# Writing out TensorE's loop over seven query tiles

## The chip, the cores and the metric

The kernel runs on one NeuronCore of one Trainium2 chip. The metric is the device time of one execution in microseconds (us). The kernel before takes 7639.18 us, the median of three runs (7633.58 to 7642.79).

## The reference, cut to what matters

The reference is one block of a vision transformer on a batch of 8 sequences with 4096 tokens of 64 features: a dynamic 3x3 convolution, an attention, and a mixture of experts. The attention is the part that this change touches:

```python
qkv = (x @ w_qkv).reshape(B, N, 3, H, hd).transpose(2, 0, 3, 1, 4)   # H = 8 heads, hd = 8
density = (std + grad) * 0.5
threshold = jnp.mean(density) + 0.5 * jnp.std(density, ddof=1)
high_info = density > threshold
local = jnp.abs(pos[None, :] - pos[:, None]) < LOCAL_WINDOW          # 16
mask = jnp.where(local[None, :, :] | high_info[:, None, :], 0.0, NEG_INF)
attn = softmax(einsum('bhid,bhjd->bhij', q, k) * scale + mask[:, None, :, :])
out = einsum('bhij,bhjd->bhid', attn, v)
return out.transpose(0, 2, 1, 3).reshape(B, N, C) @ w_proj + b_proj
```

Each query attends to the keys of its own neighbourhood and to the keys of high information, whose number depends on the data.

## The kernel before

The kernel runs in stages, one behind the other: the convolution and its norm, the choice of keys, the projection to queries, keys and values, `attend` (some 5300 us of the profile), the router and the experts. Only `attend` is changed.

In `attend` the chosen keys of each sequence have been gathered in front, and `n` is the number of blocks of 256 such keys; it is read from memory for each batch (`Count.batch`, line 798) and is at least 4. The 4096 queries of a batch are cut into 8 tiles (`NQ`) of 512, and each tile is worked in two units `g` = 0 and 1 of four heads each. So there are 8 x 8 x 2 = 128 units.

A unit on TensorE (`unit`, lines 1068 to 1242) has a head, a loop and an end. The head makes the local scores (`local_mask` at line 1004, `local_scores` at line 1010), the first scores against gathered keys (`score`, line 1087), the local values (line 1080), and a first pass of `body`; after it come the sums of the unit before, turned round at line 1052. The loop `pe.Fori(1, n - 2)` at line 1197 runs `body` n - 3 times; a body makes 8 score products, 16 products that look for the next unit's maxima (line 984), and the values (line 1093). The end makes the last scores and values, and the local scores of the unit that follows (`local_first`). ScalarE takes the exponentials of the scores (line 1310, the local ones at line 1298), VectorE the maxima (line 1366), GpSimd copies key and value blocks into place (lines 1491, 1497, 1503), and the SP queue loads the next queries and keys.

Each engine has its own program, and they meet at semaphores. The order of the units is in `schedule`, which ScalarE, VectorE, GpSimd and TensorE all call: a loop over the batches; in it the lead (maxima of the first unit); then a loop over tiles 0 to 6, with both units written out in its body; then tile 7, written out behind the loop, since it has nothing to look ahead to. The tile loop's jump back is taken 6 times in a batch, 48 times in all. In this document a seam is the place where unit 1 of a tile ends and unit 0 of the next begins. There are 48 seams with a jump, and 8 seams, from tile 6 to tile 7, at which the loop runs out and the program goes straight on. Between unit 0 and unit 1 of a tile there is no jump either.

Of the kernel before, what the change touches and what calls it, by code (L numbers as in the profile page):

```python
# [711 lines left out]
def attend(nc, d, keep):  # L712
    G, HG = 2, NH // 2
    Q = 512
    NQ = NTOK // Q
# [19 lines left out]
    with ExitStack() as ctx:  # L735
# [51 lines left out]
        class Count:  # L787
# [13 lines left out]
            def unit(self, U):  # L801
                self.e = self.eng.snap(self.reg_e)
                self.k = self.eng.snap(self.reg_k)
                self.z = self.eng.snap(self.reg_z)
                self.pr = self.eng.snap(self.k * 8 + (U * 4 + PRIME))
                self.pv = self.eng.snap(self.k * 2 + PRIME)
# [7 lines left out]
                self.eng.reg_add(self.reg_k, self.reg_k, self.n)  # L814
                self.eng.reg_add(self.reg_z, self.reg_z, self.n * 6)

        def schedule(eng, count, lead, unit):
            def one(T, g, ahead, ahead2):
                count.unit(T * G + g)
                unit(T, g, ahead, ahead2)  # L820
                count.unit_done(ahead, ahead2)

            with eng.Fori(0, B) as b:
                count.batch(b)
                lead(b)
                count.lead_done()
                with eng.Fori(0, NQ - 1) as q:
                    for g in range(G):
                        one(b * NQ + q, g, True, True)
                one(b * NQ + (NQ - 1), 0, True, False)  # L830
                one(b * NQ + (NQ - 1), 1, False, False)

# [125 lines left out]
        def _(pe):  # L958
            mm = nc.tensor.matmul
            count = Count(pe)  # L960
# [285 lines left out]
            for h in range(HG):  # L1246
                last = mm(ps_o[32 * h:32 * h + 32, :], part128[:, :], ot[:, :], start=True, stop=True)
            last.then_inc(s_o0, 1)
            schedule(pe, count, lead, unit)
            e = pe.snap(count.reg_e)  # L1250
            pe.wait_ge(s_ot, PRIME + UNITS + 1)
            pe.wait_ge(s_mr, e + (PRIME - 1))
# [10 lines left out]
        def _(act):  # L1263
# [71 lines left out]

            act.wait_ge(s_o0, PRIME + 1)
            schedule(act, count, lead, unit)
            k = act.snap(count.reg_k)
            sums_out(UNITS, act.snap(k * 2 + PRIME))
# [3 lines left out]
        def _(dve):  # L1343
# [78 lines left out]
            def unit(T, g, ahead, ahead2):  # L1422
# [29 lines left out]
                if ahead2:  # L1452
                    for j in range(2):
                        maxima_windows(e + (n * 4 - 2), j)
                    for m in range(4):
                        maxima_block(e + (n * 4 + m), 0, m, m % 2)

            schedule(dve, count, lead, unit)
            e = dve.snap(count.reg_e)
            normalise(UNITS, B * NQ, 0, e)  # L1460
# [544 lines left out]
```

## Time and profile before

| | us |
|---|---|
| median of three runs | 7639.18 (7633.58 to 7642.79) |
| the profiled execution, its own time | 7631.2 |
| its span | 7629.5 |
| TensorE busy with matmuls | 5920.2 (78%) |
| VectorE busy | 4847.6 (64%) |
| ScalarE busy | 4282.4 (56%) |
| GpSimd busy | 2130.2 (28%) |

Busy time is counted over all stages; a matmul's end is modelled, and register, branch and semaphore instructions are not counted as busy.

How the rows further down are read. A row of the costliest groups has line, engine, operation, output<-input, shapes and count, then busy us, mean ns of one, and idle us before it with what ended it. A row of the timeline has the start in us from the span's start, how long the merged instructions took together in us, engine, line, operation, tiles and count, and in brackets the idle time of the engine before them and what ended it; "issue" means that the profile shows nothing that the engine waited for. A row of waits has who waited for whom: us in total, times, longest us; PEld is TensorE's loading of weights. A row of windows has the stretch, its length in us, the busy us and count of PE, PEld, DVE, ACT and POOL in this order, then the granted TensorE clock (1.00 is the full clock), the share of the DMA engines and GB/s. A row of the queues has packets, MB and the share of 16 engines.

### The profile page before, as it was taken

To read this page: it belongs to the slowest core of one execution; us is meant where nothing else is said; L and a number is where in the kernel's file an instruction comes from. 1 tells how busy PE (TensorE), PEld (TensorE's weight loads), DVE (VectorE), ACT (ScalarE), POOL (GpSimd) and SP (SyncE) were. 2 spreads that over 40 slices of the span, in tenths; PEclk is the share of its full clock that TensorE was granted. 3 is DMA by queue.
4 is the path that set the end of the run, shared out by engine and by line. 5 is a ranking of instruction groups with operands and counts; after the bars stand their busy time and mean duration, and the time that the engine had idled before them with its cause. 6 is when DMAs were issued, how large, how long until landed. Compare 5 with 4: busy or idle time off the path is not lost. (4 is left out here: it accounts for less than half of the span.)

```text
span 7629.5 us, 216339 instructions
## 1 busy us (share of the span) xinstructions
PE 5920.2 (78%) x65070; PEld 2773.6 (36%) x65071; DVE 4847.6 (64%) x5231; ACT 4282.4 (56%) x7527; POOL 2130.2 (28%) x5154
## 2 busy tenths in 40 slices
PE   1321979488788888888888888888788888864997
PEld 1221657233333333333333333333333333332554
DVE  5565434477677767775775776777677577744554
ACT  0000545366577767775775676667577766742443
POOL 0002740122222222222222222222222222202888
PEclk6655555688789989898998898889899888976999
DMA  4531977311010101001110110111101011110000
GB/s 82 100 60 39 264 177 162 66 24 25 20 34 20 24 18 32 22 21 32 25 24 21 37 24 21 35 25 24 31 20 24 20 23 24 23 47 12 28 27 28
DMA packets 673628, 335.85 MB, mean 44 GB/s; under 512 B 536840, under 2 KB 611656, under 8 KB 672456
## 3 DMA queue, kind: packets, MB, share of 16 engines
q1 hardware_dynamic: 598984, 300.70, 17.7%
q10 hardware_dynamic: 65792, 16.78, 1.1%
q8 instruction: 556, 9.11, 0.5%
q0 software_dynamic: 8192, 8.40, 0.4%
q14 instruction: 104, 0.85, 0.0%
HBM read 186.35 MB, written 136.85 MB: 42 GB/s over the span
## 5 line engine op out<-in xcount | busy, mean ns | idle before, releaser
L1366 DVE TENSOR_REDUCE a_mx<-a_ps_m 128x1024 f32 (+1 forms) x2752 | 3229.6, 1220 | 1180.6 <-PE a_ps_m L984 1109.2
L1310 ACT ACTIVATE a_probs<-a_ps_s 128x512 f32<-128x512 f32 x5504 | 2972.1, 595 | 870.3 <-PE a_ps_s L1087 800.5
L1093 PE MATMUL a_ps_o<-a_probs,a_vs 128*9 128x256 f32 x22016 | 1778.1, 392 | 11.5 <-ACT a_probs L1310 10.7
L1087 PE MATMUL a_ps_s<-a_qe,a_ks 64*128 64x512 bf16 x5504 | 1312.7, 414 | 201.7 <-ACT a_probs L1298 122.1
L984 PE MATMUL a_ps_m<-a_km,a_qm 64*128 64x256 bf16 x11008 | 1271.4, 299 | 130.9 <-DVE a_mx L1366 92.2
L1497 POOL COPY a_ks<-a_kc 128x256 bf16 x1376 | 550.7, 400 | 2207.4 <-PE a_ps_s L1087 1340.7
L1491 POOL COPY a_km<-a_kc 128x256 bf16 x1392 | 557.0, 400 | 1454.8 <-PE a_ps_m L984 1179.8
L1087 PEld LDWEIGHTS a_ps_s<-a_qe,a_ks 64*128 64x128 bf16 x5504 | 354.5, 95 | 1350.0 <-issue 1014.1
L984 PEld LDWEIGHTS a_ps_m<-a_km,a_qm 64*128 64x128 bf16 x11008 | 549.2, 98 | 535.8 <-issue 356.1
L1093 PEld LDWEIGHTS a_ps_o<-a_probs,a_vs 128*9 128x9 f32 x22016 | 355.2, 89 | 545.4 <-issue 396.2
L1298 ACT ACTIVATE a_probs<-a_ps_s 96x512 f32<-96x512 f32 x512 | 275.8, 588 | 486.2 <-PE a_ps_o L1093 313.1
L1004 PE MATMUL a_ps_s<-a_band_k,a_identb 128*96 128x512 bf16 x512 | 221.8, 446 | 360.2 <-ACT a_qe L1283 136.8
L219 PE MATMUL df<-xn_all,shift 128*128 x128 | 63.4, 659 | 473.2 <-DVE xn_all L294 473.2
L1503 POOL COPY a_vs<-a_vc 128x36 f32 x1376 | 292.8, 213 | 405.8 <-PE a_ps_o L1093 393.9
L1358 DVE TENSOR_REDUCE a_mx<-a_ps_m 128x8 f32<-128x768 f32 x256 | 234.0, 953 | 210.4 <-PE a_ps_m L973 206.9
L1865 DVE TENSOR_TENSOR f_mix<-f_op,rw 128x384 f32<-128x384 f32 x256 | 141.5, 553 | 308.2 <-PE f_op L1947 306.0
L705 DVE TENSOR_TENSOR rest<-qk,part 128x512 f32<-128x512 f32 x128 | 88.7, 693 | 379.8 <-ACT part L652 379.8
L1920 ACT ACTIVATE f_a<-f_up,f_b 128x512 f32<-128x512 f32 x192 | 131.9, 687 | 302.9 <-PE f_up L1939 302.9
L685 PEld LDWEIGHTS vp<-wv,xt 65*128 65x128 f32 x1024 | 250.0, 334 | 132.3 <-issue 132.3
L628 POOL DMA_INDIRECT tokc_dram<-xn_all,pos x256 | 256.2, 1001 | 115.2 <-issue 115.2
L1891 POOL TENSOR_TENSOR f_tmp<-f_b,rw 128x384 f32<-128x384 f32 x256 | 204.1, 828 | 257.5 <-DMA f_b<-in_expert_b 257.5
L1283 ACT COPY a_qe<-a_ps_s 8x1024 bf16<-8x1024 bf16 x256 | 256.8, 1003 | 24.5 <-PE a_ps_s L999 12.2
(240 smaller groups left out, 6007.3 us busy)
## 6 DMA issues: line engine op xcount, KB each, us to landing
op_dram<-part SPq DMA_DIRECT2D x224, 256.0 KB
v_dram<-vt SPq DMA_DIRECT2D x64, 288.0 KB, 5.1
a_kl<-op_dram SPq DMA_DIRECT2D x256, 68.0 KB
op_dram<-part SPq DMA_DIRECT2D x32, 512.0 KB
a_qm<-op_dram SPq DMA_DIRECT2D x256, 64.0 KB, 1.9
a_qe<-op_dram SPq DMA_DIRECT2D x256, 64.0 KB, 1.9
xs<-in_x SPq DMA_DIRECT2D x16, 1008.0 KB
a_vl<-v_dram SPq DMA_DIRECT2D x128, 72.0 KB, 2.6
```

Source lines behind the costliest of these rows:

```text
L628: pool.indirect_dma_start(out=d["tokc_dram"], out_offset=bass.IndirectOffsetOnAxis(ap=pos[:, k:k + 1], axis=0), in_=xn_all[:, p, C + c * W ...
L685: last = nc.tensor.matmul(vp[:, c, VW * q:VW * q + VW], xt[:, c, 128 * q:128 * q + 128], wv[:, :, :].rearrange("c h e -> c (h e)"), start= ...
L984: last = mm(ps_m[:, slot, hh, ITER * i:ITER * i + ITER], qm[half(hh), g, j, 128 * sub:128 * sub + 128], km[half(hh), j, :], start=True, st ...
L1087: mm(ps_s[:, (banks or PAIR_BANKS)[p][hh], :], ks[half(hh), c, jj, :], qe[half(hh), g, jj, :], start=True, stop=True).then_inc(s_sc, 1)
L1093: last = mm(ps_o[32 * h:32 * h + VW, n0:n0 + Q // 2], vs[:, c, VW * h:VW * h + VW], probs[:, c, h, n0:n0 + Q // 2], start=False, stop=end, ...
L1283: nc.scalar.copy(qe[r, g, :, :].rearrange("p j n -> p (j n)"), mt_b[r, :]).then_inc(s_row, 1)
L1298: nc.scalar.activation(probs[0:KW, 1, 2 * jj + hh, :], ps_s[0:KW, LOCAL_BANKS[jj][hh], :], ACT.Exp).then_inc(s_pr, 1)
L1310: nc.scalar.activation(probs[:, c, 2 * jj + hh, :], ps_s[:, banks[hh], :], ACT.Exp).then_inc(s_pr, 1)
L1366: v.tensor_reduce(out, ps_m[:, slot, :, :].rearrange("p hh (i n) -> p hh i n", i=2), AX.X, ALU.max).then_inc(s_mr, entries)
L1491: g_.tensor_copy(km[:, j, :], kc[:, ds(count.b % 2, 1), 2 * g + j, ds(at * ITER, ITER)].rearrange("p a n -> p (a n)")).then_inc(s_stage, 1)
L1497: g_.tensor_copy(ks[:, c, :, :], kc[:, ds(count.b % 2, 1), 2 * g:2 * g + 2, ds(it * ITER + CH * c, CH)] .rearrange("p a j n -> p (a j) n") ...
L1503: g_.tensor_copy(vs[:, c, :], vc[:, ds((count.b % 2) * NCH + it * 2 + c, 1), HG * VW * g:HG * VW * (g + 1)].rearrange("p a v -> p (a v)")) ...
```

## The change

`schedule` gets a flag. With it, the tiles 0 to 6 are a loop of the generating Python program, so that their instructions stand seven times in a row in the engine's program, with `q` a constant in each. Only TensorE's call sets the flag. The loop over batches, the loop in the lead and the loop over `body` within each unit stay loops on TensorE too.

```diff
-        def schedule(eng, count, lead, unit):
+        def schedule(eng, count, lead, unit, straight=False):
...
-                with eng.Fori(0, NQ - 1) as q:
-                    for g in range(G):
-                        one(b * NQ + q, g, True, True)
+                if straight:
+                    for q in range(NQ - 1):
+                        for g in range(G):
+                            one(b * NQ + q, g, True, True)
+                else:
+                    with eng.Fori(0, NQ - 1) as q:
+                        for g in range(G):
+                            one(b * NQ + q, g, True, True)
                 one(b * NQ + (NQ - 1), 0, True, False)
                 one(b * NQ + (NQ - 1), 1, False, False)
...
-            schedule(pe, count, lead, unit)
+            schedule(pe, count, lead, unit, straight=True)
```

## Rows read from the trace of the kernel before

**Rows 1.** The page's busy times.
```profile
PE 5920.2 (78%) x65070; PEld 2773.6 (36%) x65071; DVE 4847.6 (64%) x5231; ACT 4282.4 (56%) x7527; POOL 2130.2 (28%) x5154
```

**Rows 2.** Windows, 1000 us of the attention.
```profile
2000.00:3000.00 1000.00, 852.55 (x10902) 352.14 (x10902) 702.54 (x739) 674.17 (x1213) 247.43 (x791) 0.87 0.12 25
```

**Rows 3.** The page's costliest groups: exponentials and scores.
```profile
L1310 ACT ACTIVATE a_probs<-a_ps_s 128x512 f32<-128x512 f32 x5504 | 2972.1, 595 | 870.3 <-PE a_ps_s L1087 800.5
...
L1087 PE MATMUL a_ps_s<-a_qe,a_ks 64*128 64x512 bf16 x5504 | 1312.7, 414 | 201.7 <-ACT a_probs L1298 122.1
```

**Rows 4.** Timeline of ScalarE inside a unit's loop.
```profile
3088.68 4.50 ACT L1310 ACTIVATE a_probs<-a_ps_s 128x512 f32<-128x512 f32 x8 [0.20 <-PE a_ps_s L1087]
```

**Rows 5.** Timeline of TensorE at a seam with a jump.
```profile
3061.07 0.62 PE L1093 MATMUL a_ps_o<-a_probs,a_vs 128*9 128x256 f32 x8
3064.42 1.08 PE L1004 MATMUL a_ps_s<-a_band_k,a_identb 128*96 128x512 bf16 x2 [2.73 <-issue]
...
3074.09 0.66 PE L1052 MATMUL a_ps_m<-ident,a_ot 128*128 128x128 f32 x4
```

**Rows 6.** Timeline of TensorE at a seam without a jump.
```profile
3402.56 0.62 PE L1093 MATMUL a_ps_o<-a_probs,a_vs 128*9 128x256 f32 x8
3403.11 0.42 PE L1004 MATMUL a_ps_s<-a_band_k,a_identb 128*96 128x512 bf16 x1
3404.26 0.39 PE L1004 MATMUL a_ps_s<-a_band_k,a_identb 128*96 128x512 bf16 x1 [0.74 <-ACT a_probs L1298]
...
3412.58 0.63 PE L1052 MATMUL a_ps_m<-ident,a_ot 128*128 128x128 f32 x4
```

**Rows 7.** Waits of TensorE, the whole span.
```profile
PE a_ps_s L1004 <- issue: 132.7, 48, 3.3
PE a_ps_s L1004 <- ACT a_probs L1298: 48.1, 80, 0.8
```

**Rows 8.** Timeline, first and last seam with a jump.
```profile
1526.83 0.62 PE L1093 MATMUL a_ps_o<-a_probs,a_vs 128*9 128x256 f32 x8
...
1539.45 0.63 PE L1052 MATMUL a_ps_m<-ident,a_ot 128*128 128x128 f32 x4 [0.44 <-DVE a_mx L1366]
...
6585.03 0.62 PE L1093 MATMUL a_ps_o<-a_probs,a_vs 128*9 128x256 f32 x8
...
6597.73 0.63 PE L1052 MATMUL a_ps_m<-ident,a_ot 128*128 128x128 f32 x4 [0.36 <-DVE a_mx L1366]
```

**Rows 9.** Timeline, first and last seam without a jump.
```profile
1983.22 0.62 PE L1093 MATMUL a_ps_o<-a_probs,a_vs 128*9 128x256 f32 x8
...
1993.52 0.63 PE L1052 MATMUL a_ps_m<-ident,a_ot 128*128 128x128 f32 x4 [0.43 <-DVE a_mx L1366]
...
6660.45 0.62 PE L1093 MATMUL a_ps_o<-a_probs,a_vs 128*9 128x256 f32 x8
...
6671.15 0.77 PE L1052 MATMUL a_ps_m<-ident,a_ot 128*128 128x128 f32 x4
```

**Rows 10.** Timeline of the other engines at the seam of Rows 5.
```profile
3062.12 1.08 ACT L1298 ACTIVATE a_probs<-a_ps_s 96x512 f32<-96x512 f32 x2 [2.37 <-PE a_ps_o L1093]
...
3068.62 2.43 DVE L1366 TENSOR_REDUCE a_mx<-a_ps_m 128x4 f32<-128x1024 f32 x2 [6.09 <-PE a_ps_m L984]
...
3066.54 0.40 POOL L1497 COPY a_ks<-a_kc 128x256 bf16 x1 [8.05 <-PE a_ps_s L1010]
```

**Rows 11.** Windows: two stretches of the same work, unit 0 to unit 1.
```profile
2819.48:2859.77 40.29, 35.88 (x496) 15.06 (x497) 31.87 (x34) 30.79 (x57) 10.88 (x37) 0.96 0.09 19
2903.36:2946.45 43.09, 39.12 (x499) 15.75 (x497) 32.10 (x33) 31.24 (x57) 11.15 (x36) 0.85 0.09 20
```

**Rows 12.** Windows: one whole tile, seam to seam.
```profile
3064.40:3151.40 87.00, 77.74 (x996) 32.21 (x996) 64.15 (x67) 61.63 (x111) 22.32 (x72) 0.87 0.10 21
```

**Rows 13.** Waits of TensorE's weight loads for issue.
```profile
PEld a_ps_s L1087 <- issue: 1014.1, 1987, 1.3
```

**Rows 14.** The page's queue of instruction code.
```profile
q8 instruction: 556, 9.11, 0.5%
```

## Prediction

> **What bounds the kernel now.** I read the busy times first, then the windows by stage, the timeline inside a unit, the timeline at the seams between units, and last the waits. The busy times [rows 1] put TensorE first with 78%, but they average over stages. A window of the attention [rows 2] shows TensorE at 853, VectorE at 703 and ScalarE at 674 of 1000 us: no engine is full. The timeline tells why. Inside a unit's loop ScalarE runs eight exponentials in 4.50 us with 0.20 us of idle before them [rows 4], and eight are one pass of `body` (5504 of them at 595 ns, [rows 3]): there it sets the pace, and nothing that TensorE saves would show. At a seam the picture turns. The exponentials of the next unit need scores, and these need TensorE to get on; whatever TensorE loses there, all engines lose.
>
> The seam with a jump has such a loss [rows 5]. After the last values at 3061.07 TensorE does nothing for 2.73 us, released by "issue", so by no semaphore, and then begins the local masks of the next tile. A seam of the same code without a jump [rows 6] has no such gap: values at 3402.56, first mask at 3403.11. Over the span, TensorE waits for issue ahead of line 1004 exactly 48 times, 132.7 us in total, 2.76 us each and 3.3 at most [rows 7]. And 48 is the number of jumps back of the tile loop: 6 in each of 8 batches. So this is what taking the jump costs.
>
> **The change, part by part.** *Removed: 48 jumps back.* The gross price is 132.7 us. Not all is gained, because another wait is late next. Where TensorE comes at once, the second mask needs a PSUM bank that ScalarE frees with its first local exponential; without a jump TensorE waits 0.74 us there [rows 6]. That wait has 80 occurrences and 48.1 us, 0.60 us each [rows 7]; 80 is the 72 places without a jump (64 inside tiles, 8 between them) and 8 elsewhere. At a new straight seam it appears. Sum by waits: 48 x (2.76 - 0.60) = 104 us.
>
> A second way takes the whole seam, with everything that comes after the gap. I measure from the last values ahead of the seam to the turned sums (line 1052), where the same instructions lie between in both kinds. With the jump it is 13.02 us [rows 5], and 12.62 and 12.70 us at the first and last of them [rows 8]; without it, 10.02 us [rows 6], and 10.30 and 10.70 us at the first and last [rows 9]. These three pairs give 3.00, 2.32 and 2.00 us. The means over all 48 and all 8 in the timeline, of which rows 8 and 9 are first and last, are 12.76 and 10.51 us, a difference of 2.25 us. The 20th exponential behind the seam is still earlier by as much, after which ScalarE's own pace rules, so the lead is kept and not given back. 48 x 2.25 = 108 us. I take this, as it contains all that follows the gap, which the waits leave out.
>
> *What the control does not have.* At the seam from tile 6 to 7, ScalarE, VectorE, GpSimd and SP leave their loops as well; after the change they still jump back at 48 seams while TensorE does not. Are their jumps hidden? ScalarE starts its next exponential at 3062.12, 0.43 us after the values that release it have ended at 3061.69 [rows 5, 10], in spite of its jump; at most 0.43 us is left of it, and the time of that release does not move. VectorE's first reduction behind the jump and GpSimd's first copy wait for TensorE's new products, with 6.09 and 8.05 us of idle before them [rows 10]; TensorE will be some 2.25 to 2.7 us earlier there, which leaves over 3 and over 5 us of cover. Cost nothing; if a cover failed, the engine's jump would at worst cost what TensorE's does, and the gain at each seam would sink towards zero.
>
> *Register work.* With `q` constant, a few of the address and count sums of a unit fold into constants. TensorE's sequencer runs ahead of its array inside a unit, hidden behind the exponentials. I bound it by -5 and +5 us and take 0. The jump itself and the counter are within the gap already priced.
>
> *Added: code.* Between two seams TensorE executes 996 loads and 996 matmuls [rows 12], of which 2 x 2 further passes of `body` at 56 each are repeats (this batch has n = 6): so 772 pairs, 1544 instructions and their waits, stand in the loop body. They will stand seven times. In straight order the program brought its code along without a stall before: inside the tile of rows 12 no such gap for issue stands. So I take 0 for the six further copies, bounded by 0 below and, above, by one gap of 2.76 us wherever a jump back inside a unit would need its code again; that is priced as a rival.
>
> The Trainium skill bears on this in two places which don't agree. "Runtime: NRT & Kernel Launch", section "Instruction fetch mechanics", gives TensorE room for 2048 instructions and refills of 256. By that figure the loop body, about 1700 with its waits by my estimate, would stay in place, its jump would be free, and the change would bring 0 us. The trace disagrees: 48 gaps of 2.76 us. The same section also warns that a taken branch beyond a window of two pages forces a fetch before execution goes on, and a body of some 6.6 pages is beyond that; by this rule, the gain is the gap. The trace agrees, by the same row. As an estimate from that page's 256 per refill, the loop's body costs at least 7 fetches a pass plus one ahead in vain, and straight code 6.6, so the instruction queue's 556 packets [rows 14] should fall by some 60 to 120.
>
> *The clock.* The granted clock is not steady, and where its low stretches lie matters: the same work from unit 0 to unit 1 took 40.29 us with a mean clock of 0.96 and 43.09 with 0.85 [rows 11]. The change moves these stretches. In the three batches with n = 6 there are 21 such pairs; if a net 9 of them change side, that is 9 x 2.8 = 25 us either way. I take 0 and keep 25 for the range.
>
> Sum against the profiled execution: 7631.2 - 108 = 7523 us (span 7629.5 - 108 = 7521.5). Its own time lies 8 us under the median of three runs, so for the median: 7639.18 - 108 = 7531 us.
>
> **Rivals.** *Cover gone.* One of the other engines, most likely VectorE, turns out late at its own jump once TensorE no longer waits. For it: they keep jumps that TensorE has lost. Against it: the idle times above. With half the gain left, 54 us: 7585.
>
> *The gap is not the jump.* The gap could belong to the head of tile code, met anew at each seam, whatever leads there. For it: "issue" names no cause. Against it: the seam from tile 6 to 7, which has the same head and no gap. It would give 7639, no change.
>
> *Slower: short loops that now lie badly.* Each of the 14 new copies keeps its loop over `body`. Where a copy happens to lie across the edge of what the engine holds, each jump back would meet the same 2.76 us gap. The counts: 5504 scores, 8 for each of n, make a total n of 688 over 128 units, which is five batches with n = 5 and three with n = 6; jumps back are n - 4 in each unit, so 5 x 14 x 1 + 3 x 14 x 2 = 154 in the copies. If half of them stall: 77 x 2.76 = 213 us, less 108: 105 slower, 7744. It decides from 39 stalled jumps on. Against it: ahead of the scores of line 1087, with which each pass begins, no weight load ever waited over 1.3 us for issue [rows 13], so none of the four loops over `body` in the program of before stalls so. The skill's "Advanced Engine Details and Errata", section "ISA Cache", speaks for this rival: it allows two lines of 256 instructions and no more. By an estimate from it, a loop of 112 matmuls and loads and some 14 others lies across an edge in half of all places. That four loops all escaped by place alone would then be about 1 in 16, so I believe rather that lying across an edge is free.
>
> **How the numbers follow.** The jump's gap gone and kept so: 0.84. Cover gone, half the gain: 0.06. No change: 0.05. Slower by bad places: 0.05. The time is that of the first case, 7531. Its range: the smallest of the three pairs, 2.00 x 48 = 96 us, less 25 for the clock, gives 71, 7568; the largest, 3.00 x 48 = 144 us, gives 7495, which I take as the low end too. This holds about 8 in 10. A measurement of this kernel can tell 0.2%, 15 us, from no change. Faster: 0.84 + 0.06 = 0.90; same 0.05; slower 0.05.
>
> **What would show it.** In the profile of the changed kernel the row "PE line 1004 <- issue, 48 times" should be gone; "line 1004 <- ACT line 1298" should have 120 or more occurrences at about 0.6 to 0.75 us; all seams should take 10 to 10.7 us from values to turned sums; ScalarE's and TensorE's busy times should stay within 1% (TensorE's somewhat lower, by a better clock), with the attention about 108 us shorter; the instruction queue's packets should be near 470. The forecast is wrong if the gap returns under another line, if VectorE or GpSimd begin their work behind the seam with a release by issue, or if gaps above 2 us show ahead of line 1087 within units.

## The result

The changed kernel takes 7442.79 us, the median of four runs (7430.47 to 7456.63), against 7636.38 for the kernel before (four runs, 7631.93 to 7642.79). The ratio is 0.9746, 95% interval 0.9727 to 0.9765: 194 us faster. I had forecast 108 us and a range from 7495 to 7568. The direction and the place were right, the size was not: 86 us more came than the forecast had, and the time lies outside its range.

The page of the changed kernel, its busy times and its queue of instruction code, as in [rows 1] and [rows 14]:

```profile
PE 5840.5 (78%) x65070; PEld 2728.0 (37%) x65071; DVE 4850.1 (65%) x5231; ACT 4277.2 (57%) x7527; POOL 2132.4 (29%) x5154
...
q8 instruction: 444, 7.27, 0.4%
```

Every engine has the same instructions as before, and all but TensorE the same busy time within 6 us. TensorE's fell by 80 us (5920.2 to 5840.5) for the same 65070 matmuls: part of them ran quicker. The code queue went from 556 packets to 444.

TensorE's waits ahead of the local masks, first those of the kernel before that [rows 7] does not have, then all of the changed kernel (lines lie 5 further down there: 1009 is 1004 of before, 1303 is 1298, 1315 is 1310, 1288 is 1283):

```profile
PE a_ps_s L1004 <- ACT a_qe L1283: 136.8, 120, 1.7
...
PE a_ps_s L1004 <- ACT a_probs L1310: 42.6, 120, 0.5
```

```profile
PE a_ps_s L1009 <- ACT a_qe L1288: 136.9, 120, 1.7
...
PE a_ps_s L1009 <- ACT a_probs L1303: 91.0, 128, 0.8
PE a_ps_s L1009 <- ACT a_probs L1315: 28.2, 120, 0.2
```

The 48 waits for issue, 132.7 us, are gone. The wait for the first local exponential is late next, as forecast: 128 times and 0.71 us each, where 80 and 0.60 stood. The third row is one that I had not read: the wait between the two masks of `local_first` fell from 42.6 to 28.2 us, though nothing jumps there.

A seam of the changed kernel, at which the kernel before had a jump (compare [rows 5] and [rows 6]); last values, masks, turned sums:

```profile
2994.76 0.62 PE L1098 MATMUL a_ps_o<-a_probs,a_vs 128*9 128x256 f32 x8
2995.31 0.42 PE L1009 MATMUL a_ps_s<-a_band_k,a_identb 128*96 128x512 bf16 x1
2996.55 0.39 PE L1009 MATMUL a_ps_s<-a_band_k,a_identb 128*96 128x512 bf16 x1 [0.82 <-ACT a_probs L1303]
...
3005.25 0.86 PE L1057 MATMUL a_ps_m<-ident,a_ot 128*128 128x128 f32 x4
```

It looks like a seam without a jump. From the start of these values to the turned sums the 48 former jump seams now take 10.2 us in the mean, where they took 12.76: 2.6 us each. But the 64 places between unit 0 and unit 1 of a tile, which never had a jump, are quicker too, by 0.61 us each (10.39 to 9.77, measured in the same way), and there is more beyond the turned sums. Windows over the same work, the tiles of the third batch from the first turned sums to the last, in the kernel before and in the changed one (stretch, us, busy us and counts of PE, PEld, DVE, ACT and POOL, then the granted TensorE clock, DMA share, GB/s):

```profile
2819.48:3451.27 631.79, 557.99 (x7401) 234.52 (x7401) 470.04 (x493) 462.43 (x833) 166.09 (x537) 0.91 0.12 25
```

```profile
2763.92:3368.72 604.80, 542.47 (x7402) 226.03 (x7401) 470.25 (x493) 462.37 (x833) 166.59 (x537) 0.95 0.12 26
```

27 us less in one batch, of which 6 jumps at 2.25 us make 13.5. TensorE's busy time, for the same matmuls, makes 15.5 of the 27 (557.99 to 542.47), its idle time the rest. The mean granted clock went from 0.91 to 0.95. As the clock has two levels, 1.2 and 2.4 GHz, a mean of 0.91 is the low one for 18% of the time and 0.95 for 10%. Added up from the granted clock over the tiles of all 8 batches, TensorE ran at 1.2 GHz for 842 us in the kernel before and for 574 in the changed one.

### The profile page after: what moved, and what is told of

Read it like the earlier page. It is cut to its first block and busy times, and to the rows that moved or that the text cites. A ratio compares the mean times of both kernels' runs of the same rounds, so it can differ in the third digit from the quotient of the medians.

```text
span 7441.3 us, 216131 instructions
## 1 busy us (share of the span) xinstructions
PE 5840.5 (78%) x65070; PEld 2728.0 (37%) x65071; DVE 4850.1 (65%) x5231; ACT 4277.2 (57%) x7527; POOL 2132.4 (29%) x5154
## 5 line engine op out<-in xcount | busy, mean ns | idle before, releaser
L1098 PE MATMUL a_ps_o<-a_probs,a_vs 128*9 128x256 f32 x22016 | 1769.0, 390 | 11.5 <-ACT a_probs L1315 10.7
L1092 PE MATMUL a_ps_s<-a_qe,a_ks 64*128 64x512 bf16 x5504 | 1270.4, 406 | 205.6 <-ACT a_probs L1303 121.9
L989 PE MATMUL a_ps_m<-a_km,a_qm 64*128 64x256 bf16 x11008 | 1232.6, 294 | 129.7 <-DVE a_mx L1371 92.3
L989 PEld LDWEIGHTS a_ps_m<-a_km,a_qm 64*128 64x128 bf16 x11008 | 530.0, 97 | 535.0 <-issue 357.8
L1288 ACT COPY a_qe<-a_ps_s 8x1024 bf16<-8x1024 bf16 x256 | 257.0, 1004 | 26.6 <-PE a_ps_s L1004 20.7
```

The lines of the kernel that those rows point to most:

```text
L989: last = mm(ps_m[:, slot, hh, ITER * i:ITER * i + ITER], qm[half(hh), g, j, 128 * sub:128 * sub + 128], km[half(hh), j, :], start=True, st ...
L1092: mm(ps_s[:, (banks or PAIR_BANKS)[p][hh], :], ks[half(hh), c, jj, :], qe[half(hh), g, jj, :], start=True, stop=True).then_inc(s_sc, 1)
L1098: last = mm(ps_o[32 * h:32 * h + VW, n0:n0 + Q // 2], vs[:, c, VW * h:VW * h + VW], probs[:, c, h, n0:n0 + Q // 2], start=False, stop=end, ...
L1288: nc.scalar.copy(qe[r, g, :, :].rearrange("p j n -> p (j n)"), mt_b[r, :]).then_inc(s_row, 1)
```

## The experiments

Theories for the 86 us, at the start: *clock* (the gap of a jump costs its own time and then half speed at this and the following seams), *fetch* (after a jump the following pages of code come late, in steps too small to show as a gap), and *registers* (with `q` constant every unit has fewer sums). All times below are medians. Runs of the kernel before stood beside each, and the ratio to them is given, with its 95% interval. A seam's time is taken as above, from the start of the last values to the turned sums, and a sum of low clock is over the tiles of all 8 batches.

**1. A gap without a jump, long.** The seven tiles stay written out; behind unit 1 of tiles 0 to 5 TensorE's program gets instructions that only increment a semaphore.

```diff
                         for g in range(G):
                             one(b * NQ + q, g, True, True)
+                        if q < NQ - 2:
+                            for _ in range(36):
+                                settle(eng)
```

> The changed kernel, with 36 semaphore increments (about 75 ns each by the sequencer's rows) put on TensorE's program at each of the 48 straight seams, so that it stands idle there for about 2.7 us with no jump and no code to fetch. Theory clock (the jump costs only its gap; the gap costs its own 2.2 us and, beyond it, low stretches of TensorE's clock at this and the following seams): all of the 194 us return, 7600 to 7650 us, and the time at the low clock in the attention returns to about 900 us. Rival fetch (after a jump the following pages of code come late and slow the next tile in small steps that show as no gap): only the gap returns, 48 x 2.2 = about 106 us, 7550 us. Rival registers (constant q makes every unit quicker): the same 7550 us.

Measured: 7675.17 us, ratio 1.0053 (1.0036 to 1.0070). The gap came out longer than meant:

```profile
PE a_ps_s L1012 <- issue: 213.0, 48, 4.7
...
PE a_ps_s L1012 <- ACT a_probs L1306: 52.9, 80, 0.8
```

4.44 us each instead of 2.7, so the time can't be compared with the forecast as it stands. Over the changed kernel (0.9746) it is 0.0307, 234 us, for waits that grew by 213.0 + 52.9 - 91.0 = 175 us. And one thing speaks against the theory of the clock as I had put it: the places between unit 0 and unit 1 stay quick, 9.84 us against 9.77 in the changed kernel and 10.39 before (mean of 64). A gap at a tile's seam does not slow the seam inside the tile.

**2. The same, short.** 18 increments in place of 36.

> As delay36 with 18 increments, a gap of about 1.3 us. By the waits alone 48 x (1.3 - 0.7) = 29 us come back, 7470 us. Theory clock expects more than that, since low stretches come back too: 7490 to 7560 us. The rivals expect 7470 us.

Measured: 7506.50 us, ratio 0.9826 (0.9810 to 0.9843). The row is

```profile
PE a_ps_s L1012 <- issue: 78.0, 48, 1.8
```

so 1.63 us each. The waits grew by 78.0 + 52.9 - 91.0 = 40 us, the time by 0.0080, 61 us. So a gap costs more than its wait: about 1.3 times with the long one, and with the short one 1.5 times, though there the 61 us are known only to some 19 either way. Low clock came back with the gaps, 815 us of it with the long one and 694 with the short one.

**3. q in a register.** The tiles stay written out, with no jump, but their sums are those of the loop.

```diff
                     for q in range(NQ - 1):
+                        eng.reg_mov(q_reg, q)
+                        at = eng.snap(q_reg)
                         for g in range(G):
-                            one(b * NQ + q, g, True, True)
+                            one(b * NQ + at, g, True, True)
```

> The changed kernel with q held in a register in each of the seven written-out tiles, so that TensorE's sums of addresses and counts are the ones of the kernel before. Theory clock: no difference, 7430 to 7455 us. Rival registers: the unexplained 85 us return, about 7525 us.

Measured: 7511.75 us, ratio 0.9842 (0.9825 to 0.9858), 69 us over the changed kernel. My own theory expected no difference; the rival was right. Its waits:

```profile
PE a_ps_s L1013 <- ACT a_probs L1307: 87.0, 128, 0.8
PE a_ps_s L1013 <- ACT a_probs L1319: 41.7, 120, 0.5
```

No wait for issue, so the jump is gone, but the second row is back at 41.7 us, where the changed kernel has 28.2 and the kernel before 42.6. The program of each suggests a cause, which experiments 5 and 6 test. In `local_first`, between the two masks, stand the waits for the loads of `qe` and `kl`. With `T` from a register their thresholds `(T + 1) * 64` and `(T + 1) * 96` need a sum each, in unit 0 alone; with `q` constant they need none. In the kernel before these two are the 64 register instructions each at lines 1021 and 1022. On the trace they last 0.05 us apiece, and they put the second mask 0.2 us later: in the kernel before it waits 0.45 us inside a tile, and 0.23 at a tile's end (third row), where no such sums stand:

```profile
3018.24 0.39 PE L1004 MATMUL a_ps_s<-a_band_k,a_identb 128*96 128x512 bf16 x1 [1.10 <-ACT a_qe L1283]
3019.08 0.39 PE L1004 MATMUL a_ps_s<-a_band_k,a_identb 128*96 128x512 bf16 x1 [0.45 <-ACT a_probs L1310]
...
3059.41 0.39 PE L1004 MATMUL a_ps_s<-a_band_k,a_identb 128*96 128x512 bf16 x1 [0.23 <-ACT a_probs L1310]
```

In the changed kernel it is 0.23 inside a tile too:

```profile
3034.34 0.39 PE L1009 MATMUL a_ps_s<-a_band_k,a_identb 128*96 128x512 bf16 x1 [0.23 <-ACT a_probs L1315]
```

The profile puts this wait down to ScalarE; what differs here is how late the sequencer comes. The low clock of this run is 710 us, 137 more than in the changed kernel.

**4. Two tiles a pass.** 16 jumps in place of 48 or none.

```diff
-                    for q in range(NQ - 1):
-                        for g in range(G):
-                            one(b * NQ + q, g, True, True)
+                    with eng.Fori(0, (NQ - 1) // 2) as q:
+                        for half_ in range(2):
+                            for g in range(G):
+                                one(b * NQ + q * 2 + half_, g, True, True)
+                    for g in range(G):
+                        one(b * NQ + (NQ - 2), g, True, True)
```

> TensorE's loop takes two tiles a pass for three passes, the seventh tile stands behind it: 2 jumps back per batch, 16 in all instead of 48 or 0. If each jump costs the same, 194 x 16/48 = 65 us above the changed kernel, 7507 us. Each jump should show a gap of 2.7 to 3 us as before. If low clock stretches come only from gaps that follow each other closely, a lone gap costs less, 7480 us.

Measured: 7533.27 us, ratio 0.9864 (0.9848 to 0.9881), 26 us over the linear forecast.

```profile
PE a_ps_s L1012 <- issue: 48.3, 16, 4.3
PE a_ps_s L1012 <- ACT a_probs L1318: 34.9, 120, 0.4
```

16 waits for issue, 3.02 us each, the number of jumps. The excess agrees with the sums: this form has them again in part, as the second row lies half way between 28.2 and 41.7. Half of 69 us and 16 jumps at 2.6 us give 7443 + 35 + 42 = 7520; the 13 us that are left are about what the interval allows.

**5. The sums alone, in the loop.** The kernel before with all its jumps; the two waits go ahead of the first mask, where TensorE waits 1.1 us for ScalarE in any case.

```diff
             def local_first(T, g, U, pr):
 
-                pe.wait_ge(s_row, PRIME + (U + 1) * 2)
-                settle(pe)
-                local_mask(0, 0)
-                pe.wait_ge(s_pr, pr - 1)
                 pe.wait_ge(s_qe[g], PRIME + (T + 1) * (16 * Q_DMAS))
                 pe.wait_ge(s_kl[g], PRIME + (T + 1) * (16 * KL_DMAS))
+                pe.wait_ge(s_row, PRIME + (U + 1) * 2)
+                settle(pe)
+                local_mask(0, 0)
+                pe.wait_ge(s_pr, pr - 1)
                 settle(pe)
```

> The kernel before with its loop, and one part alone of what the written-out form does: the waits for the loads of qe and kl, whose two register sums stand between the two local masks of the next unit on TensorE, come ahead of the first mask, where TensorE waits for ScalarE anyway. All 48 jumps stay. Theory sums (the part of the gain that is not the gap comes from these two sums between the masks inside a tile): 7637 less 40 to 70 us, 7565 to 7597 us. If the lost time lies in other sums or in the constants all over the unit: 7625 to 7645 us.

Measured: 7568.87 us, ratio 0.9926 (0.9909 to 0.9942). Two waits moved ahead of one mask bring 56 us, while all 48 jumps are there:

```profile
PE a_ps_s L1004 <- issue: 129.3, 48, 3.4
...
PE a_ps_s L1004 <- ACT a_probs L1310: 28.0, 120, 0.2
```

**6. The sums moved, in the written-out form with q in a register.** The same edit on experiment 3.

> The seven tiles written out with q in a register (7512 us), with the same two waits ahead of the first mask. Theory sums: back to the changed kernel, 7435 to 7460 us. If other sums matter: 7490 to 7520 us.

Measured: 7440.45 us, ratio 0.9747 (0.9731 to 0.9763), the changed kernel's time. So of all the sums that a register `q` brings, the two between the masks make the whole difference that can be measured.

**7. Everything put back but the jump.** Experiment 3 with 25 increments at each seam.

> The seven tiles written out with q in a register and 25 semaphore increments at each of the 48 seams: no jump and no code to fetch, but the same sums as before and a gap of about 2.7 us. If gap and sums are all there is: 7443 + 69 + 131 = 7643 us, the kernel before within 20 us. If the late code after a jump costs more than its gap, it stays under 7610 us.

Measured: 7635.92 us, ratio 1.0006 (0.9997 to 1.0016): the kernel before, to within what can be measured, with 48 gaps of 2.85 us and not one jump.

```profile
PE a_ps_s L1016 <- issue: 136.6, 48, 3.0
PE a_ps_s L1016 <- ACT a_probs L1310: 49.8, 80, 0.8
PE a_ps_s L1016 <- ACT a_probs L1322: 41.7, 120, 0.5
```

The theory of late code, as more than the gap itself, has next to nothing of the 194 us left. Not quite nothing: the kernel before has a row that is absent from the changed kernel and from this one,

```profile
PE a_ps_s L1087 <- issue: 7.2, 23, 0.6
```

and all 23 of these waits stand at seams with a jump, 6 to 7 us behind the start of the last values. So a second piece of code does come late there, for 7 us in all; the made gaps, 3.9 us longer in total than the real ones, hide part of that in the comparison.

Experiments 3, 5 and 6 and the two kernels make a square, in ratios to the kernel before:

| | sums between the masks | sums moved or gone |
|---|---|---|
| 48 jumps | 1 | 0.9926 |
| no jump | 0.9842 | 0.9747 (changed kernel 0.9746) |

The jumps are worth 0.0158 or 0.0179, 121 or 137 us; the sums 0.0074 or 0.0095, 56 or 72 us. By the intervals each of these is known to about 20 us, so the two values of a pair do not differ beyond noise.

**8. Idle time filled, in the changed kernel.** Two sums that delay a mask by 0.22 us, 64 times, so 14 us, cost 56 to 72. To see whether the clock is the reason, TensorE is given work in its short waits: a mask product written again into the same bank changes nothing.

```diff
-                local_mask(1, 0)
+                for _ in range(4):
+                    local_mask(1, 0)
                 pe.wait_ge(s_pr, pr + 1)
...
-                local_mask(0, 0)
+                for _ in range(3):
+                    local_mask(0, 0)
                 pe.wait_ge(s_pr, pr - 1)
```

> The changed kernel, in which each unit's first local masks are made again where TensorE would stand idle behind them (the mask ahead of the wait for the first local exponential 4 times instead of once, the one of the next unit 3 times), which writes the same values into the same banks. TensorE gets 640 more matmuls of 0.2 us, most of them in idle time. Theory clock (short idle times at the seams bring TensorE's clock down, and half speed behind them is what a seam costs beyond its waits): less time at the low clock, and faster than 7443 us, 7390 to 7430 us. Theory without clock: 0 to 60 us slower, 7443 to 7500 us.

Measured: 7276.40 us, ratio 0.9540 (0.9524 to 0.9556), 157 us less than the changed kernel, with 640 matmuls more; the forecast of the clock's theory was right in direction and far too small. Work that computes nothing new makes the kernel 2% faster. The low clock fell from 574 to 127 us, and the seams inside a tile from 9.77 to 8.69 us, with more matmuls in them. The window over the same tiles of the third batch:

```profile
2724.62:3321.67 597.05, 545.27 (x7475) 229.64 (x7475) 470.01 (x493) 461.82 (x833) 166.15 (x537) 0.97 0.12 26
```

**9. Filled, with the sums.** The same edit on experiment 3.

> The tiles written out with q in a register (two sums more between the local masks inside a tile) and the repeated masks. If the two sums cost 0.22 us x 64 = 14 us by themselves and the other 55 of their 69 us through the clock: 7276 + 14 = 7290 us. If all 69 us are time that TensorE itself spends: 7345 us.

Measured: 7295.34 us, ratio 0.9555 (0.9539 to 0.9571), 0.0015 or 11 us over experiment 8 by ratio, 19 by time. The low clock is 131 us here and 127 in experiment 8: with the clock held up, the two sums bring no low stretches, where without the filling they brought 137 us of them (710 against 574). They now cost no more than about their own 14 us, so the other 42 to 58 us of their cost came by the clock. One reserve: the repeated masks stand just ahead of the sums, and the row of the wait between the masks (line 1315, 28.2 us in the changed kernel) is gone in both, so the filling may also cover part of the sums' own delay.

**10. Filled, in the kernel before.** The same edit, with jumps and sums.

> The kernel before, with its 48 jumps and its register sums, and the same repeated masks as in fill_after (3 extra at the head of a unit, 2 extra in local_first). The extra matmuls fill short waits for ScalarE, and not the gap of the jump. Theory clock: TensorE's clock falls less, 7631 less 50 to 150 us, 7480 to 7580 us, and over fill_after it lies by the gap and the sums at a clock that stays up, 7276 + 48 x 2.8 + 14 = 7424 us at the least. Theory without clock: 7631 to 7690 us.

Measured: 7559.77 us, ratio 0.9894 (0.9878 to 0.9911), within the clock's forecast, 81 us under the kernel before. But it lies 264 us over experiment 9, 5.5 us a jump. The seams show where. A place inside a tile takes 8.6 us, as in experiments 8 and 9, but a seam with a jump takes 14.5 us in the mean, where it took 12.76 without the filling and 8.9 in experiment 9 without the jump: 48 x 5.6 = 267 us. So the filling made the seams with a jump longer, and all of the gain comes from the others. The timeline at such a seam:

```profile
3045.61 1.27 PE L1004 MATMUL a_ps_s<-a_band_k,a_identb 128*96 128x512 bf16 x5 [2.75 <-issue]
...
3048.45 0.29 PE L1010 MATMUL a_ps_s<-a_qe,a_kl 64*96 64x64 bf16 x3 [1.08 <-issue]
...
3052.05 1.89 PE L1081 MATMUL a_ps_o<-a_probs,a_vl 96*9 96x64 f32 x64
```

The masks come 2.75 us late; a second wait for issue follows inside the local scores (27 of them in the span, 16.1 us in total), and the 64 matmuls of the local values take 1.89 us, at the low clock. In the mean the clock is low for 10.3 us of such a seam, and for 1.0 in experiment 9. How the second wait, the extra masks behind the gap and the low clock share the 5.6 us is not shown.

**11. Filled further.** Experiment 8 with five more products, in bank 0, ahead of the first score products.

```diff
+                pe.wait_ge(s_pr, pr + 2)
+                settle(pe)
+                for _ in range(5):
+                    mm(ps_s[0:KW, 0, :], identb[:, 0:KW],
+                       band_k[:, :, :].rearrange("p a n -> p (a n)"), start=True, stop=True)
                 pe.wait_ge(s_stage, z + (PRIME + 2))
```

> fill_after with 5 more mask products in each unit, into bank 0 of the scores where TensorE waits 1.2 us for the third local exponential; the first score product writes that bank afresh. Theory clock: some of the 437 us at the low clock that are left in the attention go, 7230 to 7270 us. If the clock is up at the seams by now and only the lead brings it down: 7270 to 7300 us.

Measured: 7244.79 us, ratio 0.9484 (0.9468 to 0.9500), 200 us less than the changed kernel (0.0262), within the clock's forecast. The window over the tiles of the third batch, and the seam:

```profile
2718.82:3305.03 586.21, 548.32 (x7550) 233.02 (x7551) 469.48 (x493) 461.71 (x833) 166.14 (x537) 1.00 0.13 27
```

```profile
2945.67 1.06 PE L1009 MATMUL a_ps_s<-a_band_k,a_identb 128*96 128x512 bf16 x4
2946.91 0.39 PE L1009 MATMUL a_ps_s<-a_band_k,a_identb 128*96 128x512 bf16 x1 [0.17 <-ACT a_probs L1310]
2947.22 0.55 PE L1015 MATMUL a_ps_s<-a_qe,a_kl 64*96 64x64 bf16 x16
2947.70 1.28 PE L1169 MATMUL a_ps_s<-a_band_k,a_identb 128*96 128x512 bf16 x5
...
2950.76 1.08 PE L1086 MATMUL a_ps_o<-a_probs,a_vl 96*9 96x64 f32 x64
...
2953.91 0.63 PE L1058 MATMUL a_ps_m<-ident,a_ot 128*128 128x128 f32 x4 [0.37 <-DVE a_mx L1378]
```

The mean granted clock is 1.00: of the tiles of all 8 batches, 4046 us, 3 us are left at 1.2 GHz. The local values take 1.08 us where they took 1.89, and from the last values (2945.12) to the turned sums it is 8.79 us. This kernel beats both, with the outputs' arithmetic unchanged.

## Why the prediction was wrong

*The place and the cause of the gap: right.* The 48 waits for issue are the jumps: they go with the jumps, they are 16 when the jumps are 16, and 48 gaps made of idle instructions put the whole time back (experiment 7). That TensorE waits there for code is shown less directly: the instruction queue fell by 112 packets, within the 60 to 120 that I expected, a jump back within a unit never stalled, as straight code did not, and behind a jump a second wait for issue can follow (the row in experiment 7). This agrees with the Trainium skill, "Runtime: NRT & Kernel Launch", section "Instruction fetch mechanics", on branches that leave the window of code at hand.

*What is late next: right.* I expected 120 or more waits for the first local exponential at 0.6 to 0.75 us; there are 128 of 0.71.

*The cover of the other engines: right.* They still jump, and the seams are as short as those at which they did not (10.2 us in the mean; I had forecast 10 to 10.7 for all, and single ones lie between 8.6 and 11.3).

*The slower rival: did not come.* No wait for issue ahead of the scores of line 1092, with which a pass of `body` begins, lasts longer than before ([rows 13] is the row of before), though 14 copies of the loop lie at 14 places:

```profile
PEld a_ps_s L1092 <- issue: 1028.0, 1993, 1.3
```

*The jump's term: too small.* I took 2.25 us a jump, 108 us. The square gives 121 to 137, 2.5 to 2.85 a jump, so this term missed by 13 to 29 us. The same 48 seams, before and after, give 12.76 - 10.19 = 2.57 us, 123 us; the 8 seams of my comparison, at 10.5 us, stood a little too high for a yardstick. My sum by waits erred the other way: it let 0.60 us of wait come back at each seam, and 0.89 came (91.0 - 48.1 over 48), so that the net is 90 us and not 104. That the price is above these 90 us agrees with the made gaps, which cost 1.3 to 1.5 times the wait that they add (experiments 1, 2 and 7: 175, 40 and 99 us of wait, 234, 61 and 125 us of time).

*The step that failed: "Register work".* I bounded it by -5 and +5 us and took 0, because "TensorE's sequencer runs ahead of its array inside a unit". Wherever the sums did not matter (experiment 6), that may hold. Between the two masks of `local_first` it doesn't: the array stands idle there, so each sum delays it. The row that shows it stood in the profile, line 1004 waiting for line 1310, 0.45 us inside a tile against 0.23 at the tile's end, with the same work in front. I had it down as a wait for ScalarE and never asked why the two differ. The runs give the term 56 to 72 us.

*The clock: the sign was open, and it should not have been.* I took 0 with 25 us either way, for where low stretches lie. I did not ask what makes them. Each short idle time at a seam costs more than itself, by the low clock that comes with it: the sums' 14 us became 56 to 72, and 11 to 19 once the waits were filled. TensorE's busy time, which I expected within 1%, fell by 1.3%, the sign of it. Of the 188 us by which the profiled span fell (7629.5 to 7441.3), 80 are this busy time and 108 are idle time. So the forecast had left out the quicker matmuls; that the idle part equals its 108 us is chance, as the sums' own 14 us are in it. The Trainium skill, "TensorE: Matmul & The Clock Gate", section "A second HAM failure mode: psum-queue depth-cycling", tells of a kernel whose short pauses between groups of matmuls were enough to make the clock swing between its two levels. The trace agrees: the same tiles ran at a mean of 0.91, 0.95 and 1.00 as idle time was taken out of the seams or filled.

What stays open: how the 13 to 29 us by which the jump's term was short split between the clock and other causes; with the waits filled a jump cost 5.5 us, so the two effects don't simply add. What in the short waits brings the clock down was not worked out, only that filling them keeps it up. It was not tried to take the code fetch away while the jump stays.

## What to carry to other kernels

At a place where TensorE waits several times in a row, count every instruction between two waits, the sums for thresholds too, and put a wait whose condition has long been met where the engine stands still anyway: here that brought 56 us for two moved lines. Price idle time of TensorE at more than its length, since the clock behind it may fall: a product repeated into the same bank, in place of a wait, brought 157 and then 200 us. And where a loop's body is long (some 1700 instructions here; a body of some 126 showed nothing), look for waits for issue as many as its jumps back; written out, they are gone.

## What the runs showed of the hardware

- A taken jump back over about 1700 instructions (my estimate above) leaves TensorE idle for 2.76 us in the mean (3.3 at most; 3.02 in the mean for the loop of two tiles, 4.3 at most), while jumps back over one pass of `body`, 112 matmuls and loads and a few more, show no such wait at any of the places tried.
- Behind such a jump a second wait for issue of up to 1.4 us can appear (experiment 10: 27 times, 16.1 us). In the kernel before it is there too, 23 times and up to 0.6 us, 7.2 us in all; in the changed kernel it is absent.
- Two register instructions of 0.05 us each put a matmul 0.2 us later at a place where the array was idle (0.45 against 0.23 us of wait), and the profile books that wait to ScalarE.
- The same 64 matmuls of 96x9 by 64 columns took 1.08 us at 2.4 GHz and 1.89 at 1.2 GHz; and with ten matmuls more in the waits of each unit, the granted clock stayed at 2.4 GHz for all but 3 of the 4046 us of the tiles, where the kernel before spent 842 of 4403 us at 1.2.
